# Attention kernel on one core: scores ahead of units in a stretch, a third GpSimd mask in macro 3, an earlier shift for macro 1, the first mask on ScalarE

## The chip, the core and the metric

The kernel runs on one core of one Trainium2 chip. The metric is device microseconds (us) of one execution. The engines are called by what they do: TensorE (PE in the rows; PEld is its weight load), VectorE (DVE), ScalarE (ACT), GpSimd (POOL) and SyncE (SP), which here only issues transfers.

## What is computed

A graph attention layer with a residual and a layer norm. 512 target rows, 512 neighbours, width 128, 8 heads of 16. The same 0/1 matrix `adj` is both the adjacency and the edge type.

```
msg = h_neigh[None, :, :] + E[edge_types]
q = (h_target @ Wq.T + bq).reshape(Bt, H, DH)
k = (msg @ Wk.T + bk).reshape(Bt, Bn, H, DH)
v = (msg @ Wv.T + bv).reshape(Bt, Bn, H, DH)
scores = jnp.einsum('bhd,bnhd->bhn', q, k) / np.sqrt(DH).astype(np.float32)
mask = adjacency[:, None, :] == 0
scores = jnp.where(mask, jnp.float32(-1000000000.0), scores)
attn = jax.nn.softmax(scores, axis=-1)
attn = jnp.where(mask, jnp.float32(0.0), attn)
out = jnp.einsum('bhn,bnhd->bhd', attn, v).reshape(Bt, d)
return out @ Wo.T + bo
...
x = _layernorm(x + _L0_gnn_ref(x, L0_gnn_h_neigh, adj, adj, ...), axis=-1)
```

Where the adjacency is 0 the probability is 0, so only edges of type 1 count, and the message is simply `h_neigh + E[1]` for all of them.

## The kernel before

The work is cut into 8 **macros** (m = 0 to 7). Macro m takes the 128 target rows of tile m // 2 and the four heads of half m % 2; the heads within it are g = 0 to 3. The instruction streams of the engines are written out by hand and tied by semaphores, so each engine does its list in the order of the code and a wait holds everything behind it on that engine.

A macro goes through these steps:

- **Units** on TensorE: q times k for one head, 128 rows by 512 neighbours, into one of the banks `ps_u`. For macros 0 and 1 this is `unit` in float32 (L572); from macro 2 on it is `split_unit`, three bfloat16 passes of 512 columns (L577).
- **Maxima** on VectorE: `unit_max` adds `mask_max` (0 or a large negative number) and takes the row maximum (L448). A maximum also frees the unit's bank. `unit_bank_free` is the wait of the unit that comes next into a bank.
- **Shift**: the maximum is brought into a spare row of q, so that the scores come out less their maximum. For macros 0, 1 and 7 this is `turn_peaks` on TensorE (L603) and `add_peaks` on VectorE (L460, semaphore `shifted`); for the others it is four small transfers from SP (semaphores `peak_in`).
- **Scores** on TensorE: k times shifted q for each head in four steps t of 128 columns, float32, transposed (L648). A head that no other engine masks is first masked by `mask_scores` on TensorE (L631), which adds `mask_t`.
- **Exponentials** on ScalarE (L323), heads in the order 2, 3, 0, 1 (`HEADS`).
- **Masks of probabilities**: `POOL_HEADS[m]` lists the heads that GpSimd multiplies by the adjacency (L282), `DVE_HEADS[m]` those that VectorE masks on their way out of the bank (L467).
- **Values** on TensorE: probabilities times v and a column of ones (L703), which wait for all four exponentials and all masks of the macro.

On TensorE the order is: units of macros 0 and 1, `turn_peaks(0)`, the v projection, `mask_scores(0)`, and then for p = 2 to 7 `stretch(p)`, `values(p - 3)` (from p = 3) and `mask_scores(p - 1)`. **A stretch** interleaves the units of macro p with the scores of macro p - 2: steps 0 to 2 hold the three passes of the units of heads 0 and 1, steps 0 to 3 the scores of heads 2 and 3, steps 3 to 6 the scores of heads 0 and 1, steps 4 to 6 the units of heads 2 and 3. After stretch 7 come the scores of macros 6 and 7, values 5 to 7, the output projection and the norm. Heads of a macro lie in different row groups of 32 rows of the array, where their matmuls run side by side.

Other names: `mask0_ready` is signalled when row tile 0 of `mask_max` is made (before on VectorE, L427), `mask_ready` for the further tiles, `mask_t_ready` for `mask_t`, which ScalarE makes from the transposed adjacency `adj_t`; `lo_ready` says that GpSimd has split q or k into bfloat16 parts; `x_bo` is x plus the output bias for two row tiles and is needed by the norm at the end (L500).

Of the kernel before, what the change touches and what calls it, by code (L numbers as in the profile page):

```python
# [13 lines left out]
P = 128  # L14
BT = BN = 512
D = 128
# [37 lines left out]

POOL_HEADS = [[3, 1], [3, 0], [2, 3], [2, 3], [2, 3], [2, 3, 1], [2, 3], [2]]
DVE_HEADS = [[], [1], [1], [1], [1], [], [0, 1], [0]]

# [9 lines left out]
def attention_kernel(nc, kin, qin, vin, bv, adj, adj_t, x, bo, out):  # L67
    with ExitStack() as ctx:
# [141 lines left out]
        def _(sp):  # L210
# [3 lines left out]
            def load_adj(i):  # L214
                sp.dma_start(adj_sb[:, i, :], adj_v[:, i, :]).then_inc(adj_in[i], 16)
# [6 lines left out]
            sp.dma_start(kin_sb[:, KH + HALF:KW1], kin[:, KH + HALF:KW1]).then_inc(kin_in[1], 16)  # L222
            sp.dma_start(adj_sb[:, 0, halves[0]], adj_v[:, 0, halves[0]]).then_inc(adj_in[0], 16)
            load_adj_t(0)
            load_adj(1)
            load_adj(2)
# [21 lines left out]
        def _(pool):  # L248
# [8 lines left out]
            def split(of, hi, lo, nth):  # L257
# [18 lines left out]
                                    ALU.add).then_inc(v_ready, 1)  # L276

            def mask_probs(m, g):
                pool.wait_ge(adj_t_in[m // 4], 16)
                pool.wait_ge(exped, QUAD * m + HEADS.index(g) + 1)  # L280
                p = probs[:, m, g, :, :].bitcast(I32)
                nc.gpsimd.tensor_tensor(p, p, adj_t_sb[:, :, tile(m // 2)], ALU.mult).then_inc(pool_masked, 1)  # L282

            for m in range(MACROS):
                for g in POOL_HEADS[m]:
                    mask_probs(m, g)
                if m == 2:

                    pool.wait_ge(x_in, 16)
                    pool.wait_ge(bo_in, 16)  # L290
                    nc.gpsimd.tensor_tensor(x_bo[:], x_rows[:],
                                            bo_sb[:].rearrange("p (o d) -> p o d", o=1).broadcast_to([P, 2, D]),
                                            ALU.add).then_inc(x_bo_ready, 1)

        @block.scalar
        def _(act):
# [44 lines left out]
            act.wait_ge(kin_in[1], 16)  # L341
            nc.scalar.activation(msg[:], h_t, ACT.Identity, bias=e_1).then_inc(msg_ready, 1)
            act.wait_ge(qin_in[0], 16)
            act.wait_ge(q_proj, 2)
# [57 lines left out]
        def _(dve):  # L402
# [8 lines left out]
            for g in range(QUAD):  # L411
# [13 lines left out]
                                    ALU.add).then_inc(k_dve, 1)  # L425
            dve.wait_ge(adj_in[0], 32)
            nc.vector.tensor_scalar(mask_max[:, 0, :], adj_sb[:, 0, :], 0.0, -BIG,  # L427
                                    ALU.is_equal, ALU.mult).then_inc(mask0_ready, 1)
            dve.wait_ge(e_proj, 1)
# [93 lines left out]
            unit_max(1, [1, 2, 3])  # L523
            unit_max(2, [0, 1, 2])
            add_peaks(1)
            unit_max(2, [3])
            for p in range(3, MACROS):
# [28 lines left out]
        def _(pe):  # L556
# [104 lines left out]
            def stretch(p):  # L661
                pe.wait_ge(lo_ready, 3 + p % 2)
                unit_bank_free(p, 0)
                unit_bank_free(p, 1)
                for step in range(3 + NT):
                    if step == 0:
                        split_unit(p, 0, 0)
                        split_unit(p, 1, 0)
                        shift_ready(p - 2)
                        banks_free(p - 2, [2, 3])  # L670
                    elif step < 3:
                        split_unit(p, 0, step)
                        split_unit(p, 1, step)
                    if step < NT:
                        score(p - 2, 2, step)
                        score(p - 2, 3, step)
                    if step == 3:
                        banks_free(p - 2, [0, 1])
# [178 lines left out]
```

## Time and profile before

| | |
|---|---|
| median of 3 runs | 51.05 us (49.92 to 51.46) |
| the profiled execution | 49.21 us, of which the span of the engines' work 47.2 us |
| TensorE busy | 41.0 us (87%) |
| VectorE busy | 34.9 us (74%) |
| ScalarE busy | 31.6 us (67%) |
| GpSimd busy | 29.7 us (63%) |
| granted TensorE clock | 1.0 in all slices |

The profile is one execution on this core. Its times count from the start of the span; 2.0 us of the execution lie outside the span. The profiled execution is shorter than each of the three runs, and 1.84 us below their median.

### The profile page before, as it was taken

To read this page: it belongs to the slowest core of one execution; us is meant where nothing else is said; L and a number is where in the kernel's file an instruction comes from. 1 tells how busy PE (TensorE), PEld (TensorE's weight loads), DVE (VectorE), ACT (ScalarE), POOL (GpSimd) and SP (SyncE) were. 2 spreads that over 40 slices of the span, in tenths; PEclk is the share of its full clock that TensorE was granted. 3 is DMA by queue.
4 is the path that set the end of the run, shared out by engine and by line. 5 is a ranking of instruction groups with operands and counts; after the bars stand their busy time and mean duration, and the time that the engine had idled before them with its cause. 6 is when DMAs were issued, how large, how long until landed. Compare 5 with 4: busy or idle time off the path is not lost.

```text
span 47.2 us, 1843 instructions
## 1 busy us (share of the span) xinstructions
PE 41.0 (87%) x709; PEld 30.4 (64%) x709; DVE 34.9 (74%) x117; ACT 31.6 (67%) x65; POOL 29.7 (63%) x35
## 2 busy tenths in 40 slices
PE   3999399999979878999999999999999999989000
PEld 1318377865949286788698698697857777866000
DVE  2506459975895989979999989999902986984930
ACT  0009925895052999988979959969549999438600
POOL 4800193599987299696999966948999994000000
PEclk9999999999999999999999999999999999999999
DMA  0399799999700001110010200110000000000051
GB/s 0 62 342 317 163 365 358 204 382 391 195 0 14 0 7 1 1 15 1 0 1 0 22 1 0 1 15 0 0 0 0 14 0 0 0 0 0 2 164 56
DMA packets 6647, 3.65 MB, mean 77 GB/s; under 512 B 3184, under 2 KB 6256, under 8 KB 6640
## 3 DMA queue, kind: packets, MB, share of 16 engines
q1 hardware_dynamic: 5776, 2.70, 21.3%
q10 hardware_dynamic: 864, 0.85, 6.6%
q8 instruction: 5, 0.08, 0.7%
q14 instruction: 2, 0.02, 0.1%
HBM read 3.28 MB, written 0.26 MB: 75 GB/s over the span
## 4 chain that ended last, share of the span: by engine, by line
PE 53%; DVE 6%; POOL 5%; issue 2%; ACT 2%; POOLq 0%; ACTq 0%
PE ps_s L648 16%; PE ps_u L703 11%; PE ps_u L577 7%; PE ps_s L703 7%; POOL probs L282 5%; PE ps_s L631 3%; ACT probs L323 2%; PE ps_u L717 2%; DVE y_sb L517 2%; PE ps_u L729 1%; PE ps_u L749 1%; DVE masked L448 1%; DVE stats L505 1%; PE ps_u L631 1%; PE ps_s L749 1%
## 5 line engine op out<-in xcount | busy, mean ns | idle before, releaser
L282 POOL TENSOR_TENSOR probs<-probs,adj_t_sb 128x512 int32<-128x512 int32 x16 | 20.0, 1278 | 3.8 <-ACT probs L323 3.8
L448 DVE CUSTOM_DVE_ANT_0 masked<-ps_u,mask_max 128x512 bf16<-128x512 f32 x32 | 20.5, 687 | 2.1 <-PE ps_u L572 0.8
L323 ACT ACTIVATE probs<-ps_s 128x512 f32<-128x512 f32 x23 | 12.1, 600 | 3.7 <-PE ps_s L648 3.7
L648 PE MATMUL ps_s<-q_sb,k_sb 32*128 32x128 f32 x160 | 9.2, 283 | 0.0
L648 PEld LDWEIGHTS ps_s<-q_sb,k_sb 32*128 32x128 f32 x160 | 8.2, 186 | 0.2 <-issue 0.2
L703 PE MATMUL ps_u<-probs,v_ones 128*32 128x128 f32 x160 | 5.4, 275 | 0.2 <-POOL probs L282 0.2
L577 PE MATMUL ps_u<-k_hi,q_hi 32*128 32x512 bf16 x24 | 4.7, 379 | 0.7 <-DVE peak L448 0.4
L703 PEld LDWEIGHTS ps_u<-probs,v_ones 128*32 128x32 f32 x160 | 4.1, 109 | 1.0 <-issue 0.7
L467 DVE SCALAR_TENSOR_TENSOR probs<-mask_t,ps_s 128x512 f32<-128x512 bf16 x6 | 4.0, 685 | 1.0 <-ACT ps_s L323 0.9
L577 PE MATMUL ps_u<-k_lo,q_hi 32*128 32x512 bf16 x24 | 4.6, 375 | 0.0
L577 PE MATMUL ps_u<-k_hi,q_lo 32*128 32x512 bf16 x24 | 4.6, 375 | 0.0
L648 PE MATMUL ps_s<-qs,k_sb 32*128 32x128 f32 x72 | 4.6, 282 | 0.0
L648 PEld LDWEIGHTS ps_s<-qs,k_sb 32*128 32x128 f32 x72 | 4.1, 186 | 0.5 <-DVE qs L460 0.4
L258 POOL CAST k_hi<-k_sb 128x512 bf16<-128x512 f32 x2 | 1.2, 610 | 4.7 <-ACT k_sb L338 3.4
L572 PE MATMUL ps_u<-k_sb,q_sb 32*128 32x256 f32 x32 | 3.2, 409 | 0.7 <-ACT k_sb L338 0.7
L305 ACT ACT_TABLE_LOAD x1 | 1.3, 1283 | 3.6 <-issue 3.6
L323 ACT ACTIVATE ps_s<-ps_s 128x512 f32<-128x512 f32 x6 | 3.5, 606 | 0.0
L559 PE MATMUL ps_u<-const-bfloat16-1.0 128*128 128x512 bf16 x6 | 2.7, 623 | 0.8 <-PEq L850 0.8
L703 PE MATMUL ps_s<-probs,v_ones 128*32 128x128 f32 x96 | 3.2, 275 | 0.1
L572 PEld LDWEIGHTS ps_u<-k_sb,q_sb 32*128 32x128 f32 x32 | 2.0, 183 | 1.3 <-issue 0.8
L577 PEld LDWEIGHTS ps_u<-k_hi,q_hi 32*128 32x128 bf16 x24 | 1.3, 92 | 2.4 <-issue 1.6
L703 PEld LDWEIGHTS ps_s<-probs,v_ones 128*32 128x32 f32 x96 | 2.5, 109 | 0.5 <-ACT probs L323 0.3
(98 smaller groups left out, 70.8 us busy)
## 6 DMA issues: line engine op xcount, KB each, us to landing
adj_t_sb<-adj_t SPq DMA_DIRECT2D x2, 512.0 KB, 7.7
adj_sb<-adj SPq DMA_DIRECT2D x3, 256.0 KB, 7.5
q_sb<-peak SPq DMA_DIRECT2D x20, 0.5 KB, 2.0
kin_sb<-kin ACTq DMA_DIRECT2D x1, 194.0 KB, 3.0
qin_sb<-qin ACTq DMA_DIRECT2D x1, 192.0 KB, 5.7
qin_sb<-qin SPq DMA_DIRECT2D x1, 129.5 KB, 2.7
kin_sb<-kin SPq DMA_DIRECT2D x1, 128.0 KB, 3.0
kin_sb<-kin ACTq DMA_DIRECT2D x1, 128.0 KB, 3.3
```

The lines of the kernel that those rows point to most:

```text
L258: nc.gpsimd.tensor_copy(hi, of).then_inc(hi_ready, 1)
L282: nc.gpsimd.tensor_tensor(p, p, adj_t_sb[:, :, tile(m // 2)], ALU.mult).then_inc(pool_masked, 1)
L305: nc.scalar.activation(one[:], zeros[:, 0:1], ACT.Exp).then_inc(tables_loaded, 1)
L323: nc.scalar.activation(to, s, ACT.Exp, scale=SCALE).then_inc(exped, 1)
L448: nc.vector.tensor_tensor_reduce(masked[:, g, :], bank_of(m, g)[:], mask_max[:, m // 2, :], 1.0, FLOOR, ALU.add, ALU.max, to).then_inc(uni ...
L467: nc.vector.scalar_tensor_tensor(probs[:, m, g, :, :], mask_t[:, :, tile(m // 2)], BIG, s, ALU.add, ALU.min).then_inc(dve_masked, 1)
L559: nc.tensor.matmul(ps_u[0][:], ones[:, 0:P], ones, start=True, stop=True)
L572: return nc.tensor.matmul(bank_of(m, g)[:, cols], q_sb[strip(g), m % 2, tile(m // 2)], k_sb[strip(g), m % 2, cols], start=True, stop=True)
L577: last = nc.tensor.matmul(bank_of(m, g)[:], q_part[strip(g), m % 2, tile(m // 2)], k_part[strip(g), m % 2, :], start=(n == 0), stop=(n == 2))
L631: nc.tensor.matmul(score_bank(m, g)[:], ident[:], mask_t[:, :, tile(m // 2)], start=True, stop=False, skip_group_check=True)
L648: last = nc.tensor.matmul(score_bank(m, g)[:, tile(t)], k_sb[strip(g), q, tile(t)], shifted_q[strip(g), :], start=not by_pe(m, g), stop=Tr ...
L703: last = nc.tensor.matmul(sum_of(m)[strip(g), :], v_ones[:, t, QUAD * q + g, :], probs[:, m, g, t, :], start=(t == 0), stop=(t == NT - 1))
```

## The change

Five edits, and two moves in the order of transfers and of GpSimd's work:

- In a stretch, each step issues the scores of heads 2 and 3 ahead of the unit passes of heads 0 and 1, and the waits for the units' banks stand behind the first scores.
- Macro 3's head 1 is masked by GpSimd and no longer by VectorE.
- `add_peaks(1)` comes after the second maximum of macro 2 and no longer after the third.
- Row tile 0 of `mask_max` is made by ScalarE and no longer by VectorE.
- `x_bo` is added ahead of all masks and no longer behind those of macro 2.
- SP loads `adj` tile 1 ahead of the first half of `adj_t`.

```diff
-POOL_HEADS = [[3, 1], [3, 0], [2, 3], [2, 3], [2, 3], [2, 3, 1], [2, 3], [2]]
-DVE_HEADS = [[], [1], [1], [1], [1], [], [0, 1], [0]]
+POOL_HEADS = [[3, 1], [3, 0], [2, 3], [2, 3, 1], [2, 3], [2, 3, 1], [2, 3], [2]]
+DVE_HEADS = [[], [1], [1], [], [1], [], [0, 1], [0]]
...
+            load_adj(1)
             load_adj_t(0)
-            load_adj(1)
             load_adj(2)
...
+            pool.wait_ge(x_in, 16)
+            pool.wait_ge(bo_in, 16)
+            nc.gpsimd.tensor_tensor(x_bo[:], x_rows[:],
+                                    bo_sb[:].rearrange("p (o d) -> p o d", o=1).broadcast_to([P, 2, D]),
+                                    ALU.add).then_inc(x_bo_ready, 1)
+
             def mask_probs(m, g):
...
-                if m == 2:
-
-                    pool.wait_ge(x_in, 16)
-                    pool.wait_ge(bo_in, 16)
-                    nc.gpsimd.tensor_tensor(x_bo[:], x_rows[:],
-                                            bo_sb[:].rearrange("p (o d) -> p o d", o=1).broadcast_to([P, 2, D]),
-                                            ALU.add).then_inc(x_bo_ready, 1)
...
             nc.scalar.activation(msg[:], h_t, ACT.Identity, bias=e_1).then_inc(msg_ready, 1)
+            act.wait_ge(adj_in[0], 32)
+            nc.scalar.activation(mask_max[:, 0, :], adj_sb[:, 0, :], ACT.Copy, bias=-BIG,
+                                 scale=BIG).then_inc(mask0_ready, 1)
...
-            dve.wait_ge(adj_in[0], 32)
-            nc.vector.tensor_scalar(mask_max[:, 0, :], adj_sb[:, 0, :], 0.0, -BIG,
-                                    ALU.is_equal, ALU.mult).then_inc(mask0_ready, 1)
...
-            unit_max(2, [0, 1, 2])
+            unit_max(2, [0, 1])
             add_peaks(1)
-            unit_max(2, [3])
+            unit_max(2, [2, 3])
...
             def stretch(p):
                 pe.wait_ge(lo_ready, 3 + p % 2)
-                unit_bank_free(p, 0)
-                unit_bank_free(p, 1)
+                shift_ready(p - 2)
+                banks_free(p - 2, [2, 3])
                 for step in range(3 + NT):
-                    if step == 0:
-                        split_unit(p, 0, 0)
-                        split_unit(p, 1, 0)
-                        shift_ready(p - 2)
-                        banks_free(p - 2, [2, 3])
-                    elif step < 3:
-                        split_unit(p, 0, step)
-                        split_unit(p, 1, step)
                     if step < NT:
                         score(p - 2, 2, step)
                         score(p - 2, 3, step)
+                    if step < 3:
+                        for g in (0, 1):
+                            if step == 0:
+                                unit_bank_free(p, g)
+                            split_unit(p, g, step)
```

On TensorE, at the start of stretch 2 (units of macro 2, scores of macro 0), the change reads so; `ps_u` rows are units, `ps_s` rows scores:

```order
-L577 MATMUL ps_u1<-k_hi,q_hi 128x512 [waits unit_maxed2,unit_maxed1,lo_ready]
-L577 MATMUL ps_u2<-k_hi,q_hi 128x512
-L648 MATMUL ps_s2<-qs,k_sb 128x128 [waits q_act,shifted]
-L648 MATMUL ps_s3<-qs,k_sb 128x128
...
+L648 MATMUL ps_s2<-qs,k_sb 128x128 [waits q_act,shifted,lo_ready]
+L648 MATMUL ps_s3<-qs,k_sb 128x128
+L577 MATMUL ps_u1<-k_hi,q_hi 128x512 [waits unit_maxed1]
+L577 MATMUL ps_u2<-k_hi,q_hi 128x512 [waits unit_maxed2]
+L648 MATMUL ps_s2<-qs,k_sb 128x128
```

The first scores no longer stand behind the two maxima, and only the second unit waits for the second of them; stretches 3 to 7 are changed in the same way.

On GpSimd, from the value tile on, with all 16 masks before and 17 after:

```order
 L273 TENSOR_TENSOR v_ones<-v_sb,bv_sb 128x32x16 [waits v_copied,bv_in]
-L282 TENSOR_TENSOR probs<-probs,adj_t_sb 128x512 [waits exped,adj_t_in0] x6
-L291 TENSOR_TENSOR x_bo<-x_rows,bo_sb 128x256 [waits bo_in,x_in]
-L282 TENSOR_TENSOR probs<-probs,adj_t_sb 128x512 [waits exped,adj_t_in0] x2
-L282 TENSOR_TENSOR probs<-probs,adj_t_sb 128x512 [waits exped,adj_t_in1] x8
+L281 TENSOR_TENSOR x_bo<-x_rows,bo_sb 128x256 [waits bo_in,x_in]
+L289 TENSOR_TENSOR probs<-probs,adj_t_sb 128x512 [waits exped,adj_t_in0] x9
+L289 TENSOR_TENSOR probs<-probs,adj_t_sb 128x512 [waits exped,adj_t_in1] x8
```

The bias sum moved from the seventh place to the first, and a third mask of macro 3 stands ahead of those of macro 4.

On VectorE, among the maxima of macro 2 (the `masked,peak` rows):

```order
 L448 ISA masked,peak<-ps_u2,mask_max 128x512 [waits unit_maxed1,unit_scored1]
 L448 ISA peak 128x1
+L460 TENSOR_TENSOR qs<-ps_u1,q_sb 128x128 [waits peak_turned,q_act]
 L448 ISA masked,peak<-ps_u3,mask_max 128x512 [waits unit_maxed2,unit_scored2]
 L448 ISA peak 128x1
-L460 TENSOR_TENSOR qs<-ps_u1,q_sb 128x128 [waits peak_turned,q_act]
```

The shift of macro 1 went from behind the third maximum to ahead of it.

## Rows read from the trace of the kernel before

**Rows 1.** The chain that ended last, by engine.

```profile
PE 53%; DVE 6%; POOL 5%; issue 2%; ACT 2%; POOLq 0%; ACTq 0%
```

**Rows 2.** The chain in order of time: start, length, engine, tile, line.

```profile
15.07 1.09 ACT probs L323 x2
...
16.30 0.89 POOL probs L282
...
17.52 1.28 POOL probs L282
...
18.94 1.08 PE ps_u L703 x32
...
38.23 0.10 issue
```

**Rows 3.** VectorE's timeline: start, length, line, form; in brackets idle before and its releaser.

```profile
6.39 1.43 DVE L427 TENSOR_SCALAR mask_max<-adj_sb 128x512 bf16<-128x512 int32 x1 [0.87 <-DMA adj_sb<-adj]
...
7.86 0.69 DVE L448 CUSTOM_DVE_ANT_0 masked<-ps_u,mask_max 128x512 bf16<-128x512 f32 x1
...
11.20 0.69 DVE L448 CUSTOM_DVE_ANT_0 masked<-ps_u,mask_max 128x512 bf16<-128x512 f32 x1 [0.80 <-PE ps_u L572]
...
12.07 0.29 DVE L460 TENSOR_TENSOR qs<-ps_s,q_sb 128x128 f32<-128x128 f32 x1 [0.17 <-PE ps_s L603]
...
23.67 0.68 DVE L467 SCALAR_TENSOR_TENSOR probs<-mask_t,ps_s 128x512 f32<-128x512 bf16 x1
...
26.91 0.68 DVE L467 SCALAR_TENSOR_TENSOR probs<-mask_t,ps_s 128x512 f32<-128x512 bf16 x1
```

**Rows 4.** ScalarE's timeline.

```profile
7.43 0.37 ACT L345 ACTIVATE q_sb<-ps_s,qin_sb 128x128 f32<-128x128 f32 x1 [1.20 <-PE ps_s L567]
...
10.62 0.62 ACT L315 ACTIVATE mask_t<-adj_t_sb 128x512 bf16<-128x512 int32 x1
...
24.61 1.59 ACT L323 ACTIVATE probs<-ps_s 128x512 f32<-128x512 f32 x3 [0.29 <-PE ps_s L648]
...
31.26 2.07 ACT L323 ACTIVATE probs<-ps_s 128x512 f32<-128x512 f32 x4 [0.38 <-PE ps_s L648]
```

**Rows 5.** GpSimd's timeline.

```profile
6.39 1.16 POOL L260 TENSOR_TENSOR k_lo<-k_sb,k_hi 128x512 bf16<-128x512 f32 x1
...
13.79 1.26 POOL L273 TENSOR_TENSOR v_ones<-v_sb,bv_sb 128x512 f32<-128x512 f32 x1 [0.23 <-ACT v_sb L360]
...
24.67 0.74 POOL L291 TENSOR_TENSOR x_bo<-x_rows,bo_sb 128x256 f32<-128x256 f32 x1
25.36 2.52 POOL L282 TENSOR_TENSOR probs<-probs,adj_t_sb 128x512 int32<-128x512 int32 x2
...
32.00 7.46 POOL L282 TENSOR_TENSOR probs<-probs,adj_t_sb 128x512 int32<-128x512 int32 x6 [0.72 <-ACT probs L323]
```

**Rows 6.** TensorE's timeline: units of macros 0 and 1, stretches, values.

```profile
5.77 1.15 PE L572 MATMUL ps_u<-k_sb,q_sb 32*128 32x256 f32 x16 [0.72 <-ACT k_sb L338]
...
9.52 2.05 PE L572 MATMUL ps_u<-k_sb,q_sb 32*128 32x256 f32 x16
...
23.42 0.39 PE L577 MATMUL ps_u<-k_hi,q_hi 32*128 32x512 bf16 x2
...
25.50 1.08 PE L703 MATMUL ps_u<-probs,v_ones 128*32 128x128 f32 x32
...
26.84 0.39 PE L577 MATMUL ps_u<-k_hi,q_hi 32*128 32x512 bf16 x2
...
28.73 1.08 PE L703 MATMUL ps_u<-probs,v_ones 128*32 128x128 f32 x32
```

**Rows 7.** SP's issues of `adj_t` half 0 and of `adj` tiles 1, 2.

```profile
2.10 0.43 SPq L219 DMA_DIRECT2D adj_t_sb<-adj_t  x1
2.58 0.98 SPq L215 DMA_DIRECT2D adj_sb<-adj  x2
```

**Rows 8.** Transfers issued from 2.05 to 2.5 us: KB, us to landing.

```profile
adj_t_sb<-adj_t SPq DMA_DIRECT2D x1, 512.0 KB, 6.9
```

## The prediction

> **What bounds the kernel now.** I read the chain that ended last first: more than half of the span is TensorE [rows 1]. In order of time it has two parts. Up to 18.94 us it runs over several engines: exponentials of macro 0 at 15.07, GpSimd's two masks of macro 0 at 16.30 and 17.52, and only then the values of macro 0 [rows 2]. From there TensorE goes from stretch to values to stretch with hardly a gap until the tail; at 38.23 there is one more gap, and it is GpSimd again [rows 2]: six masks stand there in one unbroken row from 32.00 to 39.46 [rows 5], the fifth ends at 32.00 + 5 x 1.24 = 38.2, and values of macro 6 start behind it. So there are three places to price: the start, where a chain over all engines decides; the steady part, where a stretch on TensorE lasts as long as its waits make it; and GpSimd's list, which is released by the first exponential of macro 5.
>
> For the steady part, compare two stretches: 23.42 to 25.50 is 2.08 us, 26.84 to 28.73 is 1.89 [rows 6]. In both, the scores of heads 0 and 1 need the bank that VectorE's mask of the macro before leaves, and that mask ends at 24.35 and at 27.59 [rows 3], each time 1.15 us before the values start. VectorE is late there by 0.1 to 0.3 us.
>
> **First mask on ScalarE.** VectorE's mask of tile 0 starts at 6.39, when `adj` lands, and takes 1.43 us; the first maximum starts at 7.86 [rows 3]. On ScalarE an int32 tile of the same size costs 0.62, as the mask at 10.62 does [rows 4]. ScalarE then stands idle for 1.20 us until 7.43 [rows 4], so 6.39 to 7.02 is covered; if `adj` landed later than 6.8, `q_sb` would slip. The units are done at 5.77 + 1.15 = 6.92 [rows 6]. The first maximum starts at about 7.08: **0.78 us earlier**.
>
> The 1.43 us is long for such a tile, and beside it GpSimd's `k_lo` runs from 6.39 to 7.55 [rows 3, 5]. The Trainium skill (SBUF — State Buffer, Who interferes with whom) says that a VectorE `tensor_scalar` in a two-port mode and a GpSimd instruction exclude each other for the whole instruction, while ScalarE waits for nobody. By that rule the mask waited until 7.55 and ran 0.27 us, and the move to ScalarE can't bring the wait back. The same section says that a VectorE instruction with at most one SBUF input, outside those modes, does not contend with GpSimd: the maxima (one input in PSUM) stand at 0.69 both at 7.86, beside `k_lo`, and at 11.20.
>
> **What that does to the start.** TensorE's units of macro 1 take 2.05 us against 1.15 for the same 16 passes of macro 0 [rows 6]: head 3 waits for the last maximum of macro 0, and the second halves of all heads stand behind it. With the maxima 0.78 earlier, head 3's first half starts near 9.68 in place of 10.45, the heads 0 to 2 are done near 10.65, the first maximum of macro 1 starts at 10.70 in place of 11.20 and `turn_peaks(0)` is 0.78 earlier, so that `add_peaks(0)` (12.07 before) comes at 11.31 [rows 3]. From there the maxima are 0.76 earlier. `mask_scores(0)` comes to 12.1 and needs `mask_t`. Its transfer `adj_t` is issued at 2.10 and lands 6.9 us later, at 9.0 [rows 7, 8]; behind 256 KB more, and issued 0.48 later, I put it at 10.1 (bounds 9.5 to 11.2), and ScalarE reads it at 10.62 [rows 4]. Cost nothing; from a landing at 11.5 on it would cost. That `adj` tile 1 is there sooner gains nothing either: ScalarE reaches it just ahead of 10.62.
>
> **Scores ahead of units.** In stretch 2 the first scores start behind `mask_scores(0)` at 12.6, but step 1 stands behind the wait for the second unit's bank, near 12.87. So the gain is not the whole wait, only the first step. Exponentials of macro 0 start near 13.95 in place of 15.07 [rows 2]: 1.1 earlier. In the steady stretches no maximum is waited for at the start of a stretch, so there the order gains nothing. Its cost I take as nothing: weights for units and scores of different row groups are loaded side by side. Bounds 0 and 0.2 us per stretch (a rival, below).
>
> **`x_bo` and GpSimd at the start.** `v_ones` started at 13.79 after 0.23 idle [rows 5]; with v earlier it starts at 13.55 and ends at 14.8. `x_bo` costs 0.74 [rows 5] and now stands there: to 15.5. The second exponential would release the first mask at 15.18 (16.30 - 1.12), so `x_bo` costs 0.3 of the 1.1: the masks run from 15.45 and the values of macro 0 start at 18.94 - 0.85 = 18.09. TensorE would come to them at about 17.9. **Gain here 0.85 us**; with `x_bo` hidden it would be at most 1.05.
>
> **Earlier shift of macro 1.** It lets the first scores of stretch 3 start sooner, but the second unit there still needs the third maximum, which the shift now delays by its own 0.29. TensorE gains 0.7 in place of 0.78 at that point; both are covered by GpSimd's masks and by ScalarE, which has two mask tiles to make before the exponentials of macro 1. Worth 0 (bounds -0.1 and 0.1).
>
> **Steady part to macro 3.** Nothing in stretches 4 and 5 changes but the start, so values of macro 2 go from 25.50 to 24.65, exponentials of macro 3 from 24.61 to 23.76.
>
> **Third mask on GpSimd.** VectorE loses 0.68 at 26.91 [rows 3], and stretch 6 no longer waits for it: about 0.1 (bounds 0 and 0.2). GpSimd gains a mask. It starts a macro 0.74 after the exponential of head 2 (31.26 to 32.00) [rows 4, 5], `x_bo` is out of its way, and three masks take 1.24 + 1.24 + 1.28 = 3.76 (two: 2.52) [rows 5]. So: 23.76 + 0.74 + 3.76 = 28.26, and 0.14 later, as at 17.52 + 1.28 to 18.94 [rows 2], the values of macro 3: **28.40**. Before they started at 28.73 [rows 6]; TensorE now comes to them at 28.73 - 0.85 - 0.1 = 27.8. It waits 0.6 us, and behind that wait are `mask_scores(5)` and stretch 7 with all that follows. Of 0.85 gained, **0.33 is left**.
>
> **After it.** VectorE is early in stretch 7, which could gain 0.1 to 0.2 there. But the exponentials of macro 5 start with that stretch's first scores, 0.33 earlier, and GpSimd's unbroken six masks follow them: the fifth ends at 38.22 - 0.33 = 37.9 and values of macro 6 stand behind it. Nothing more is gained. The tail is unchanged.
>
> **Sum.** Span 47.2 - 0.33 = 46.9, execution 49.21 - 0.33 = 48.9 us. The three runs' median is 1.84 higher; the same 0.33 taken from it gives 51.05 - 0.33 = **50.7 us**.
>
> **Rivals.**
> 1. *The third mask is covered.* If TensorE came to the values of macro 3 no sooner than GpSimd (its stretches 4 to 6 longer than I take, or the masks released sooner), then 0.85 + 0.1 = 0.95 would go through to macro 5 and the six masks: 50.1 us. For it: VectorE gets 0.68 us free just there. Against it: three masks from 24.50 cannot end before 28.2. With more at the start as well (1.05 + 0.1 there, 0.1 to 0.2 in stretch 7) it would be 1.2 us: 49.85.
> 2. *The start gives little.* If another wait takes the place of the one removed (the q projections on TensorE to 9.52, ScalarE's two mask tiles ahead of macro 1), 0.2 us is left, and the third mask then costs nearly 0.6 - 0.1 at macro 3: 51.05 - 0.2 + 0.5 = 51.35. For it: the start crosses all engines, and 0.85 rests on six waits moving together.
> 3. *Scores ahead of units make the units late (slower).* If the array takes weights strictly in order, both passes of the first scores go ahead of the units, about 0.2 us in each of 6 stretches, in front of VectorE, whose maxima and masks then hold the scores of heads 0 and 1. Six times 0.2 is 1.2: 50.7 + 1.2 = 51.9, and slower by 2% if the start gives nothing too. The place is the first step of a stretch; it decides from 0.1 us each. Against it: at 23.42 units and scores start together, with neither held by the other [rows 6].
> 4. *`adj_t` is late.* Landing at 12.8 in place of 10.1 would hold `mask_scores(0)` by 1.3 and end at 51.8 to 52.2.
> The Trainium skill (Perfetto Trace Analysis, Optimizing Scalar/DVE Operations) warns that moving work between VectorE and GpSimd might not help, since they share an SBUF read port. If it held for the maxima, the third mask would also stretch one or two of them; they stand at 0.69 with GpSimd at work or not, so I give that no chance of its own.
>
> **How the numbers follow.** My forecast (0.2 to 0.5 us gained) has a chance of 0.47. Rival 1 has 0.27, of which 0.13 is its stronger form; rival 2 has 0.16, rival 3 0.07, rival 4 0.03. Two per cent, about what a measurement here can tell from no change, is 1.0 us: faster takes the stronger form of rival 1 and a little of its rest, 0.15; slower takes rival 4 and half of rival 3, 0.07; within 2% 0.78. The range leaves out the far half of rival 1's stronger form, and rivals 3 and 4: 49.9 to 51.6.
>
> **What the profile after would show.** First maximum at 7.1; the first mask of macro 0 on GpSimd at 15.45, straight behind `x_bo`; values of macro 0 at 18.1. GpSimd's three masks of macro 3 in a row to 28.3, and an idle TensorE of about 0.6 us released by them. Values of macro 6 released by GpSimd near 38.0. The prediction is wrong if the maxima don't start by 7.3, if the gap ahead of the values of macro 3 isn't there, or if a stretch is longer than its counterpart before.

## The result, and the profile after

The changed kernel took 49.72 us (median of 20 runs, 49.20 to 51.41) against 49.65 us (20 runs, 48.76 to 51.46) of the kernel before. The ratio is 1.0099, with a 95% interval of 1.0063 to 1.0135: **slower by 1.0%, about 0.5 us**. Runs that lie more than 1.5% above the fastest of their kernel stay out of the ratio but are in the medians, which is why the medians lie closer together; the traces of e0, e7, e10, e11 and e13, used further down, are of such executions. The forecast was 0.33 us of gain, 50.7 us with a range of 49.9 to 51.6. The spans of the two profiled executions are 47.7 and 47.2 us, so the same 0.5 us can be looked for in the traces.

VectorE at the start, after the change (start, length, line, form; in brackets idle and releaser):

```profile
7.66 0.69 DVE L448 CUSTOM_DVE_ANT_0 masked<-ps_u,mask_max 128x512 bf16<-128x512 f32 x1 [1.76 <-ACT mask_max L344]
...
10.99 0.69 DVE L448 CUSTOM_DVE_ANT_0 masked<-ps_u,mask_max 128x512 bf16<-128x512 f32 x1 [0.80 <-PE ps_u L572]
...
19.87 0.68 DVE L467 SCALAR_TENSOR_TENSOR probs<-mask_t,ps_s 128x512 f32<-128x512 bf16 x1
```

The last row is VectorE's mask of macro 1. In the trace before it is this one:

```profile
20.25 0.69 DVE L467 SCALAR_TENSOR_TENSOR probs<-mask_t,ps_s 128x512 f32<-128x512 bf16 x1
```

ScalarE: the two masks it makes, and exponentials of macros 0 and 3.

```profile
7.00 0.63 ACT L344 ACTIVATE mask_max<-adj_sb 128x512 bf16<-128x512 int32 x1 [0.76 <-DMA adj_sb<-adj]
...
11.43 0.63 ACT L315 ACTIVATE mask_t<-adj_t_sb 128x512 bf16<-128x512 int32 x1 [0.65 <-DMA adj_t_sb<-adj_t]
14.46 2.07 ACT L323 ACTIVATE probs<-ps_s 128x512 f32<-128x512 f32 x4 [1.01 <-PE ps_s L648]
...
24.45 2.07 ACT L323 ACTIVATE probs<-ps_s 128x512 f32<-128x512 f32 x4 [0.71 <-PE ps_s L648]
```

The first mask has the predicted length, 0.63, but `adj` had landed at 7.00 in place of 6.39 [rows 3], so the first maximum is only 0.20 earlier than in the trace before. `adj_t` landed at 11.4, behind the forecast of 10.1 and its upper bound of 11.2.

GpSimd from `x_bo` on:

```profile
14.93 0.73 POOL L281 TENSOR_TENSOR x_bo<-x_rows,bo_sb 128x256 f32<-128x256 f32 x1
15.69 2.50 POOL L289 TENSOR_TENSOR probs<-probs,adj_t_sb 128x512 int32<-128x512 int32 x2
...
25.19 6.20 POOL L289 TENSOR_TENSOR probs<-probs,adj_t_sb 128x512 int32<-128x512 int32 x5 [1.09 <-ACT probs L323]
32.44 7.45 POOL L289 TENSOR_TENSOR probs<-probs,adj_t_sb 128x512 int32<-128x512 int32 x6 [1.05 <-ACT probs L323]
```

Two blocks answer to [rows 5]. The block from 25.19 has five masks (three of macro 3, two of macro 4) where two stood; the third ends at 25.19 + 2 x 1.24 + 1.28 = 28.95. The block of six is there as before, 0.44 later.

TensorE:

```profile
5.76 1.15 PE L572 MATMUL ps_u<-k_sb,q_sb 32*128 32x256 f32 x16 [0.41 <-ACT k_sb L338]
...
9.58 1.80 PE L572 MATMUL ps_u<-k_sb,q_sb 32*128 32x256 f32 x16
...
22.71 0.39 PE L631 MATMUL ps_s<-mask_t,ident 128*128 128x512 bf16 x1
23.29 0.38 PE L648 MATMUL ps_s<-q_sb,k_sb 32*128 32x128 f32 x2 [0.18 <-issue]
...
25.03 1.08 PE L700 MATMUL ps_u<-probs,v_ones 128*32 128x128 f32 x32
...
26.40 0.38 PE L648 MATMUL ps_s<-q_sb,k_sb 32*128 32x128 f32 x2
...
29.18 1.08 PE L700 MATMUL ps_u<-probs,v_ones 128*32 128x128 f32 x32 [0.97 <-ACT probs L323]
```

Stretch 6, which starts at 26.40, is over at 28.2, and then TensorE stands idle for 0.97 us. The row names ScalarE, but the exponentials of macro 3 end at 24.45 + 2.07 = 26.5. What ends last ahead of 29.18 is GpSimd's third mask, at 28.95, 0.23 earlier. Before, the values started at 28.73 [rows 6] behind two masks that had ended at 25.36 + 2.52 = 27.88 [rows 5].

So the two traces can be set side by side by where the difference stood (us, before against after, and the forecast):

```
                              before  forecast  after   after - before
first maximum                   7.86    7.08     7.66      -0.20
first maximum of macro 1       11.20   10.70    10.99      -0.21
values of macro 0              18.94   18.09    18.33      -0.61
values of macro 1              22.08     -      21.70      -0.38
exponentials of macro 3        24.61   23.76    24.45      -0.16
values of macro 3              28.73   28.40    29.18      +0.45
last y_sb ends                 45.28   44.95    45.72      +0.44
```

Of the 0.85 forecast for the start, 0.61 was there at the values of macro 0, 0.38 at those of macro 1 and 0.16 at the exponentials of macro 3. Between the exponentials of macro 3 and its values 0.61 was lost (forecast 0.52). From there to the end nothing changed.

### The profile page after: what moved, and what is told of

It is laid out like the page before. It is cut to its first block, busy times and chain, and to the rows that moved or that the text cites. A ratio compares the mean times of both kernels' runs of the same rounds, so it can differ in the third digit from the quotient of the medians.

```text
span 47.7 us, 1841 instructions
## 1 busy us (share of the span) xinstructions
PE 41.0 (86%) x709; PEld 30.0 (63%) x709; DVE 32.8 (69%) x115; ACT 32.3 (68%) x66; POOL 31.0 (65%) x36
## 4 chain that ended last, share of the span: by engine, by line
PE 59%; ACT 15%; DVE 10%; ACTq 6%; issue 5%; DVEq 0%
PE ps_s L648 14%; PE ps_u L700 11%; ACT probs L323 8%; PE ps_u L572 6%; PE ps_u L577 6%; PE ps_s L700 4%; DVE masked L448 4%; PE ps_s L567 4%; PE ps_s L631 3%; ACT L305 3%; PE ps_u L714 2%; PE ps_s L787 2%; ACT ps_s L323 2%; PE ps_s L562 2%; DVE y_sb L517 2%
## 5 line engine op out<-in xcount | busy, mean ns | idle before, releaser
L289 POOL TENSOR_TENSOR probs<-probs,adj_t_sb 128x512 int32<-128x512 int32 x17 | 21.2, 1278 | 3.1 <-ACT probs L323 3.0
L323 ACT ACTIVATE probs<-ps_s 128x512 f32<-128x512 f32 x24 | 12.6, 600 | 3.6 <-PE ps_s L648 3.5
L648 PE MATMUL ps_s<-q_sb,k_sb 32*128 32x128 f32 x160 | 8.5, 280 | 0.2 <-issue 0.2
L648 PE MATMUL ps_s<-qs,k_sb 32*128 32x128 f32 x72 | 5.3, 280 | 0.2 <-ACT probs L323 0.2
L648 PEld LDWEIGHTS ps_s<-qs,k_sb 32*128 32x128 f32 x72 | 4.6, 186 | 1.3 <-issue 0.9
L577 PE MATMUL ps_u<-k_hi,q_hi 32*128 32x512 bf16 x24 | 5.3, 379 | 0.1
L467 DVE SCALAR_TENSOR_TENSOR probs<-mask_t,ps_s 128x512 f32<-128x512 bf16 x5 | 3.3, 684 | 0.9 <-ACT ps_s L323 0.9
L315 ACT ACTIVATE mask_t<-adj_t_sb 128x512 bf16<-128x512 int32 x4 | 2.5, 630 | 0.6 <-DMA adj_t_sb<-adj_t 0.6
L323 ACT ACTIVATE ps_s<-ps_s 128x512 f32<-128x512 f32 x5 | 2.9, 606 | 0.0
L631 PE MATMUL ps_s<-mask_t,ident 128*128 128x512 bf16 x7 | 2.5, 387 | 0.0
```

Of the source, the lines that this page charges most:

```text
L315: nc.scalar.activation(mask_t[:, :, tile(i)], adj_t_sb[:, :, tile(i)], ACT.Copy, bias=-BIG, scale=BIG).then_inc(mask_t_ready[i], 1)
L323: nc.scalar.activation(to, s, ACT.Exp, scale=SCALE).then_inc(exped, 1)
L467: nc.vector.scalar_tensor_tensor(probs[:, m, g, :, :], mask_t[:, :, tile(m // 2)], BIG, s, ALU.add, ALU.min).then_inc(dve_masked, 1)
L577: last = nc.tensor.matmul(bank_of(m, g)[:], q_part[strip(g), m % 2, tile(m // 2)], k_part[strip(g), m % 2, :], start=(n == 0), stop=(n == 2))
L631: nc.tensor.matmul(score_bank(m, g)[:], ident[:], mask_t[:, :, tile(m // 2)], start=True, stop=False, skip_group_check=True)
L648: last = nc.tensor.matmul(score_bank(m, g)[:, tile(t)], k_sb[strip(g), q, tile(t)], shifted_q[strip(g), :], start=not by_pe(m, g), stop=Tr ...
```

## The experiments

A table first, since most experiments are read by it. It has for each trace the start of the first maximum counted from the start of the units, then three segments between landmarks (us; max 1 is the first maximum of macro 1, exp 3 and values 3 the start of the exponentials and of the values of macro 3). The labels are those of the experiments below.

```
                        units-> | max 1-> | exp 3-> | values 3->
                        max 0   | exp 3   | values 3| last y_sb
before                   2.09     13.42     4.12      16.55
after                    1.89     13.45     4.73      16.54
e0_before_again          2.24     13.52     4.00      16.53
e1_two_masks             1.37     13.11     4.23      16.57
e2_third_mask_alone      1.50     13.17     4.74      16.54
e3_old_shift             1.28     13.11     4.73      16.53
e4_old_loads             1.29     13.12     4.73      16.52
e5_mask0_on_scalar       1.37     13.23     4.12      16.54
e6_scores_first_alone    1.37     13.13     4.08      16.53
e7_mask0_and_scores      2.24     13.29     4.10      16.53
e8_mask0_behind_split    2.78     13.75     4.00      16.53
e9_mask0_beside_split    2.75     13.75     4.00      16.53
e10_before_third         2.24     13.19     4.10      16.52
e11_after_again          2.52     13.32     4.73      16.52
e12_head_unmasked        1.37     13.21     3.92      16.61
e13_split_behind_mask    1.63     13.20     4.09      16.60
e14_behind_mask_scores   1.43     13.16     4.08      16.53
```

### The third mask

**e1_two_masks**: the changed kernel, with macro 3's head 1 masked by VectorE as before.

```diff
-POOL_HEADS = [[3, 1], [3, 0], [2, 3], [2, 3, 1], [2, 3], [2, 3, 1], [2, 3], [2]]
-DVE_HEADS = [[], [1], [1], [], [1], [], [0, 1], [0]]
+POOL_HEADS = [[3, 1], [3, 0], [2, 3], [2, 3], [2, 3], [2, 3, 1], [2, 3], [2]]
+DVE_HEADS = [[], [1], [1], [1], [1], [], [0, 1], [0]]
```

> The changed kernel with macro 3's head 1 masked by VectorE again, all else kept. Theory G (GpSimd's third mask of macro 3 holds the values of macro 3, 0.97 us idle on TensorE ahead of 29.18): the gap goes, VectorE's mask comes back at about 26.8, values of macro 3 start at 28.6 to 28.7, and the time is 0.1 to 0.3 us below the kernel before, ratio 0.994 to 0.998. Rival S (the new order of scores and units makes stretches longer): the gap goes but the ratio stays at 1.005 to 1.01.

Measured: 49.35 us against 49.36, ratio 0.998 (0.9894 to 1.0067). The slowdown isn't seen any more with this one table entry changed: 0.9980 / 1.0099 is 1.2% less than the change, 0.6 us, though e1's interval just reaches that of the change. The trace tells more. GpSimd and TensorE:

```profile
24.95 2.51 POOL L289 TENSOR_TENSOR probs<-probs,adj_t_sb 128x512 int32<-128x512 int32 x2 [0.66 <-ACT probs L323]
...
28.45 1.08 PE L700 MATMUL ps_u<-probs,v_ones 128*32 128x128 f32 x32
```

The masks end at 24.95 + 2.51 = 27.46, and TensorE comes to the values 1.0 us later without a gap.

**e2_third_mask_alone**: the kernel before with the third mask and nothing else (the edit of e1 the other way).

> The kernel before with only the third GpSimd mask of macro 3 in place of VectorE's. Theory G: masks of macro 3 run 25.4 to 29.1, values of macro 3 start at 29.2 in place of 28.73, everything behind is 0.5 us later: ratio 1.009 to 1.011. Rival (VectorE's relief of 0.68 us pays for it in stretch 7): ratio 0.998 to 1.003.

Measured: 49.88 us against 49.36, ratio 1.0185 (1.0088 to 1.0281), slower, and by more than was expected.

```profile
25.21 6.20 POOL L282 TENSOR_TENSOR probs<-probs,adj_t_sb 128x512 int32<-128x512 int32 x5
...
29.20 1.08 PE L703 MATMUL ps_u<-probs,v_ones 128*32 128x128 f32 x32 [0.71 <-ACT probs L323]
```

The same block of five, and a gap of 0.71 us, without any other edit. In the table every trace with the third mask has 4.73 or 4.74 us from the exponentials of macro 3 to its values (five traces), and those with two masks have 4.00 to 4.23. This is shown from both sides.

**e12_head_unmasked**: does it help VectorE to lose that mask, if GpSimd doesn't take it? It is the kernel before with head 1 of macro 3 masked by no engine, so it leaves a part of the computation out.

```diff
-DVE_HEADS = [[], [1], [1], [1], [1], [], [0, 1], [0]]
+DVE_HEADS = [[], [1], [1], [], [1], [], [0, 1], [0]]
+UNMASKED = [(3, 1)]
...
-    return g not in POOL_HEADS[m] and g not in DVE_HEADS[m]
+    return g not in POOL_HEADS[m] and g not in DVE_HEADS[m] and (m, g) not in UNMASKED
```

> The kernel before with head 1 of macro 3 masked by no engine (its probabilities stay unmasked: part of the computation is left out), so that VectorE is relieved and GpSimd has no third mask. Theory G: the relief alone is worth 0.1 to 0.3 us (stretches 6 and 7 no longer wait for VectorE), ratio 0.994 to 0.999, so the third mask costs its 0.5 to 0.9 us by GpSimd's list alone. Rival V (VectorE is what bounds the steady part): 0.5 us or more, ratio 0.990 or less.

Measured: 49.24 us against 49.66 by the medians, but a ratio of 1.008 (1.0013 to 1.0148). The two point to different sides, so the times settle only that there is no large gain. In the trace the segment to the values is 3.92 us and the one after it 16.61, together 20.53; in the traces with two masks the two together are 20.53 to 20.80. So the relief of VectorE is worth between nothing and 0.3 us there. The forecast's 0.1 lies in between but isn't shown; the price of 0.6 is.

### The first mask

**e5_mask0_on_scalar**: the kernel before with the first mask on ScalarE.

```diff
+            act.wait_ge(adj_in[0], 32)
+            nc.scalar.activation(mask_max[:, 0, :], adj_sb[:, 0, :], ACT.Copy, bias=-BIG,
+                                 scale=BIG).then_inc(mask0_ready, 1)
...
-            dve.wait_ge(adj_in[0], 32)
-            nc.vector.tensor_scalar(mask_max[:, 0, :], adj_sb[:, 0, :], 0.0, -BIG,
-                                    ALU.is_equal, ALU.mult).then_inc(mask0_ready, 1)
```

> The kernel before with only the first mask moved from VectorE to ScalarE. Theory A (the prediction's first step, counted from the start of the units of macro 0): the first maximum starts 1.3 us behind the units in place of 2.1, and 0.6 to 0.8 us of it reaches the values of macro 0 and everything behind them: ratio 0.984 to 0.990. Rival P (stretch 5 waits for the transfers of macro 3's maxima or VectorE's mask, so that the start's gain is spent by then): values of macro 0 0.6 to 0.8 earlier, but ratio 0.995 to 1.000.

Measured: 49.0 us against 49.13, ratio 0.997 (0.9923 to 1.0017). The forecast's gain isn't there. VectorE's row says what the first maximum waits for now:

```profile
7.39 0.69 DVE L448 CUSTOM_DVE_ANT_0 masked<-ps_u,mask_max 128x512 bf16<-128x512 f32 x1 [0.87 <-PE ps_u L572]
```

It waits for its unit, 1.37 us behind the start of the units, and not for the mask. This edit alone can't start it sooner.

**e6_scores_first_alone**: the kernel before with the new order in a stretch, the first mask still on VectorE. The edit is that of `stretch` in the change.

> The kernel before with only the new order of a stretch (scores of heads 2 and 3 ahead of the unit passes). Theory N (no cost in a steady stretch, a little gain where maxima are waited for): stretches 4 to 7 as long as before (1.8 to 2.1 us), ratio 0.996 to 1.001. Rival S (units made late by up to 0.2 us in each stretch): maxima of macros 4 to 7 start 1.05 us or more behind their stretch in place of 0.85 to 0.95, ratio 1.005 to 1.02.

Measured: 49.02 us against 49.13, ratio 0.9959 (0.991 to 1.0008). This was meant for the order, but its trace is the one that explains e5. VectorE, then GpSimd:

```profile
6.39 0.42 DVE L427 TENSOR_SCALAR mask_max<-adj_sb 128x512 bf16<-128x512 int32 x1
...
7.41 0.69 DVE L448 CUSTOM_DVE_ANT_0 masked<-ps_u,mask_max 128x512 bf16<-128x512 f32 x1 [0.53 <-PE ps_u L572]
```

```profile
6.62 0.66 POOL L258 CAST k_hi<-k_sb 128x512 bf16<-128x512 f32 x1 [4.30 <-DVE k_sb L424]
7.36 1.15 POOL L260 TENSOR_TENSOR k_lo<-k_sb,k_hi 128x512 bf16<-128x512 f32 x1
```

The same mask, at the same 6.39, takes 0.42 us and not 1.43 [rows 3]. GpSimd's `k_lo` starts at 7.36, when the mask is long done; in the trace before it started at 6.39 too [rows 5]. With the mask on VectorE the first maximum is again 1.37 us behind the units and waits for them.

What made `k_lo` later is TensorE's first projection of k, which `k_sb` and so `k_hi` and `k_lo` wait for. The row of the trace before, then that of e6:

```profile
3.83 1.11 PE L562 MATMUL ps_s<-kin_sb 128*128 128x257 f32 x4
```

```profile
3.96 1.92 PE L562 MATMUL ps_s<-kin_sb 128*128 128x257 f32 x4
```

**e7_mask0_and_scores**: both edits together on the kernel before.

> The kernel before with both of these: first mask on ScalarE and scores first; no third mask, old shift, old loads, x_bo in its old place. Theory A: 0.8 to 0.9 us at the values of macro 0 and 0.6 to 0.9 at the end, ratio 0.982 to 0.990. Rival P: ratio 0.995 to 1.000.

Measured: 48.95 us against 49.13, ratio 0.9988 (0.995 to 1.0025): no more than each alone.

**e8_mask0_behind_split**: the late mask made on purpose. VectorE waits for the whole of `k_lo` first.

```diff
+            dve.wait_ge(lo_ready, 1)
             nc.vector.tensor_scalar(mask_max[:, 0, :], adj_sb[:, 0, :], 0.0, -BIG,
```

> The kernel before with VectorE's first mask made to wait until GpSimd's k_lo is done (one more wait, lo_ready), so that the first maximum starts about 2.1 us behind the units of macro 0 in every execution, as it did in the recorded one of before. Theory B (in most executions of before the first mask takes 0.4 us and is out of the way, and the recorded one was an exception): slower than before by what 0.7 us at the first maximum is worth, ratio 1.008 to 1.014. Rival A' (the late first maximum is the usual case in before): ratio 0.998 to 1.003.

Measured: 50.56 us against 49.54, ratio 1.033 (1.0259 to 1.0401).

```profile
8.64 0.43 DVE L428 TENSOR_SCALAR mask_max<-adj_sb 128x512 bf16<-128x512 int32 x1 [2.09 <-POOL k_lo L260]
...
9.11 0.69 DVE L449 CUSTOM_DVE_ANT_0 masked<-ps_u,mask_max 128x512 bf16<-128x512 f32 x1
```

The first maximum is 2.78 us behind the units, 1.4 more than in e5 and e6, where 0.7 more was meant, and so the time lies above the expected 1.008 to 1.014: 3.3% is 1.6 us. A late first maximum is paid about one to one at the end. The recorded execution of before says the same against e5: its first maximum is 0.72 later behind the units (2.09 against 1.37), and so is the end of its last `y_sb` (39.51 against 38.79, counted from there too). So the start matters; in the usual execution the edit had nothing to take away there.

**e9_mask0_beside_split**: the mask waits for `hi_ready`, so it starts together with `k_lo`.

```diff
+            dve.wait_ge(hi_ready, 1)
             nc.vector.tensor_scalar(mask_max[:, 0, :], adj_sb[:, 0, :], 0.0, -BIG,
```

> The kernel before with VectorE's first mask made to wait for the end of GpSimd's k_hi, so that it starts together with k_lo. Theory L (the two exclude each other): either the mask lasts 1.4 us, or it lasts 0.4 and k_lo starts behind it or ends 0.3 later. Rival (the 1.43 us came of something else): the mask lasts 0.4 to 0.7 with k_lo running beside it for its usual 1.16 us.

One run, 50.41 us. Both engines in its trace:

```profile
7.42 1.16 POOL L260 TENSOR_TENSOR k_lo<-k_sb,k_hi 128x512 bf16<-128x512 f32 x1
7.44 1.42 DVE L428 TENSOR_SCALAR mask_max<-adj_sb 128x512 bf16<-128x512 int32 x1 [0.86 <-POOL k_hi L258]
```

The 1.43 us of the trace before came back as 1.42: started 0.02 behind GpSimd's two-input operation, the mask ended 0.28 after it. In e8, with GpSimd idle, the same mask took 0.43.

**e0_before_again, e10_before_third**: the kernel before, unchanged, for more traces of it.

> The kernel before, unchanged, as a second execution with a trace and to see what the comparison says of no change. Expected of every theory: ratio 1.00 within 0.01. The trace shows how far the start (when the first operands land and the units of macro 0 start, 5.77 in the profile before) moves from one execution to the next; if it is 0.3 us or more, single traces are to be compared from the start of the units on, and not from the start of the span.

> The kernel before, unchanged, for a third trace. Theory B: units of macro 0 start at 6.0 to 6.2, the first mask takes 0.4 us, the first maximum starts 1.4 us behind the units and values of macro 0 12.3 to 12.6 behind them. Rival A': first maximum 2.1 and values 13.2 behind the units.

e0: 49.5 us (6 runs); e10: one run, 50.78. Their masks, the row of e10 first, then that of e2, which has VectorE's mask as well:

```profile
6.67 0.42 DVE L427 TENSOR_SCALAR mask_max<-adj_sb 128x512 bf16<-128x512 int32 x1
```

```profile
6.62 0.61 POOL L258 CAST k_hi<-k_sb 128x512 bf16<-128x512 f32 x1 [4.30 <-DVE k_sb L424]
...
6.79 0.71 DVE L427 TENSOR_SCALAR mask_max<-adj_sb 128x512 bf16<-128x512 int32 x1 [0.31 <-DMA adj_sb<-adj]
```

e0 has 0.43. Of six traces in which nothing forces VectorE's mask, five show 0.42 to 0.71 and only the one that the prediction was made from shows 1.43. In e0 and e10 the first maximum is nevertheless 2.24 us behind the start of the units, since the units themselves took 2.09 (1.15 in [rows 6]):

```profile
6.31 2.09 PE L572 MATMUL ps_u<-k_sb,q_sb 32*128 32x256 f32 x16
```

**e13_split_behind_mask, e14_behind_mask_scores**: if the block were worth removing, `k_lo` could wait for the mask. e13 is the kernel before with that wait, e14 has the new order in a stretch as well.

```diff
                 pool.wait_ge(hi_ready, nth)
+                if nth == 1:
+                    pool.wait_ge(mask0_ready, 1)
```

> The kernel before with one more wait: GpSimd's k_lo waits until VectorE's first mask is done, so neither can block the other. Theory B (the block of 1.0 us in the recorded execution is an exception): ratio 0.997 to 1.002. Rival A' (it is the usual case, and costs 0.7 us each time): ratio 0.984 to 0.990.

> The same wait together with the new order of a stretch, all else as before. Theory B: ratio 0.994 to 0.999, the same as the new order alone (0.996), so no version that is clearly faster. Rival A': ratio 0.980 to 0.988.

Measured: 49.62 and 49.2 us against 49.66, ratios 1.0014 (0.9934 to 1.0094) and 1.0002 (0.9917 to 1.0086). Taking the block away without moving the mask is worth nothing that can be measured either, and e13's interval leaves out the 0.984 to 0.990 expected if the block were the usual case. No version was found that is clearly faster than the kernel before.

### The other edits

**e3_old_shift**: the changed kernel with `add_peaks(1)` behind the third maximum again.

```diff
-            unit_max(2, [0, 1])
+            unit_max(2, [0, 1, 2])
             add_peaks(1)
-            unit_max(2, [2, 3])
+            unit_max(2, [3])
```

> The changed kernel with add_peaks(1) behind the third maximum of macro 2 again. Theory D (the shift put ahead of the third maximum delays it by 0.3 us, and with it the second unit of macro 3, its maxima, their transfers to q and stretch 5): second unit of stretch 3 at about 16.45 in place of 16.65, stretch 5 0.2 us earlier, ratio to before 1.005 to 1.007. Rival (the place of the shift is worth nothing, as the prediction had it): 1.009 to 1.011.

Measured: 49.48 us against 49.36, ratio 1.011 (1.0031 to 1.0189), as the change itself. The place of the shift isn't shown to matter.

**e4_old_loads**: the changed kernel with `adj_t` loaded ahead of `adj` tile 1 again.

```diff
+            load_adj_t(0)
             load_adj(1)
-            load_adj_t(0)
             load_adj(2)
```

> The changed kernel with the first half of adj_t loaded ahead of adj tile 1 again. Theory L (the 256 KB of adj tile 1 issued right behind adj tile 0 make its last part land at 7.0 in place of 6.4 and adj_t at 11.4 in place of 9.0): adj tile 0 lands at 6.4, the first maximum starts at 7.1 in place of 7.66, stretch 5 0.2 to 0.4 us earlier, ratio to before 1.002 to 1.006. Rival (the late landing is scatter of one execution): landing anywhere from 6.4 to 7.0, ratio 1.009 to 1.011.

Measured: 49.67 us against 49.36, ratio 1.0158 (1.0073 to 1.0243). No gain from the old order. Its first maximum stands at 7.37 and still its values of macro 3 at 28.76, with 4.73 us between exponentials and values.

**e11_after_again**: the changed kernel, unchanged.

> The changed kernel, unchanged, for a second trace and a second comparison. Expected: values of macro 3 22.7 us behind the start of the units of macro 0, as in the two variants with old shift and old loads (recorded: 23.4), and ratio 1.008 to 1.014. If the late landing of adj (7.0) in the recorded execution is usual and not scatter, then 23.2 to 23.5 again.

Measured: 49.84 us against 49.54, ratio 1.012 (1.006 to 1.018). `adj` was late again, and here the row of the values names GpSimd:

```profile
7.77 0.63 ACT L344 ACTIVATE mask_max<-adj_sb 128x512 bf16<-128x512 int32 x1 [1.39 <-DMA adj_sb<-adj]
...
29.81 1.08 PE L700 MATMUL ps_u<-probs,v_ones 128*32 128x128 f32 x32 [0.88 <-POOL probs L289]
```

The values stand 23.9 us behind the units (29.81 - 5.91), later than was expected, since `adj` landed 0.8 later still.

## Why the prediction was wrong

The forecast was a gain of 0.33 us, and the change costs 0.5. The measured 49.72 also lies below the range of 49.9 to 51.6: the forecast started from the median of three runs, 51.05, where twenty runs give 49.65. Two steps of the sum failed, both in the 0.85 us; the price of the third mask nearly held.

**The first step that failed is the first mask on ScalarE**, "0.78 us earlier". Its arithmetic used the 1.43 us of [rows 3] as the mask's usual price. In that execution 1.0 us of it was a wait for GpSimd's `k_lo`, which had started within 0.01 us; in five other traces the mask took 0.42 to 0.71 (e0, e2, e6, e10, e12). Then the first maximum waits for its unit on either engine, 1.37 behind the units in e5 and in e6. Against such executions moving the mask gains nothing that e5 (0.997, 0.9923 to 1.0017) or, from the other side, e13 could measure.

The Trainium skill (SBUF — State Buffer, Who interferes with whom) says that a VectorE `tensor_scalar` in a two-port mode and a GpSimd instruction exclude each other for as long as one of them runs. e9 agrees: 1.42 us, ending 0.28 behind `k_lo`. The prediction read the cause of the 1.43 rightly by it. It didn't draw the other half: such a wait exists only if GpSimd's instruction starts first, and that differs between executions. Where the first projection of k is short (1.03 to 1.19 us: before, after, e11) `k_lo` starts at 6.39 to 6.76; in the other fourteen traces it takes 1.70 to 1.92, and `k_lo` starts at 7.24 or later. In the five traces above `adj` released the mask at 6.39 to 6.82, so it was over or running by then.

One row was misread on the way: the maximum at 7.86 doesn't run beside `k_lo`, which ends at 7.55. What the prediction concluded holds all the same: the maximum at 9.09 in the trace before, beside GpSimd's cast from 8.83 to 9.44, takes 0.69.

Against the recorded execution of before, which did have the wait, the move was still worth something. It gave 0.20 in place of 0.78, since `adj` landed at 7.00 in place of 6.39. The forecast covered `adj` only by its effect on `q_sb`, and not by its effect on the first maximum.

**The second step that failed is the steady part to macro 3**, where nothing was to change but the start. The exponentials of macro 0 came 0.61 earlier where 1.1 was forecast, the values of macro 0 0.61 where 0.85 was. Of these 0.61, only 0.16 reached the exponentials of macro 3. The new order moves exponentials forward, but not the maxima: in e6 the values of macro 0 stand 12.13 us behind the start of the units, in e5 with the old order 12.45, while the maxima of macro 3 start 11.22 and 11.17 behind it. Two things hang on those maxima.

- VectorE's mask of macro 1 comes behind them. It ends at 20.55 in place of 20.94, 0.39 earlier, and the values of macro 1 start 1.15 behind it (1.14 before). So stretch 4 lasts 2.04 us (19.66 to 21.70) where it lasted 1.81 (20.27 to 22.08).
- The shift of macro 3 is four transfers of their results. The last one landed at 23.20, against 23.25 before. Stretch 5 started 0.09 later, at 23.29, which is 0.58 behind the last `mask_scores` (22.71), where stretch 6 started 0.32 behind its own (26.08 to 26.40). The exponentials of macro 3, which release GpSimd's masks, start with it.

The profile puts the idle time ahead of 23.29 down to issue. In e0, e8 and e9, where these transfers were late too, it names them for the first scores of stretch 5; this is the group on e0's page:

```profile
L648 PEld LDWEIGHTS ps_s<-q_sb,k_sb 32*128 32x128 f32 x160 | 7.9, 186 | 0.5 <-DMA q_sb<-peak 0.3
```

All this is read from traces; no experiment removed one of these two waits. From the first maximum of macro 1 to the exponentials of macro 3, five traces with the new order have 13.11 to 13.16 us (e1, e3, e4, e6, e14) and five with the old order 13.17 to 13.23 (e2, e5, e10, e12, e13); the other seven are longer in both orders, 13.29 to 13.45 (after, e7, e11) and 13.42 to 13.75 (before, e0, e8, e9). So the new order gained less than 0.1 us there, if anything. In the times, e6's 0.9959 is at most a small gain, its interval just reaching no change.

**`x_bo`.** Forecast: it holds the first mask by 0.3. In the changed kernel's trace it ends at 15.66 and the masks start at 15.69, when the second exponential would have released them too (14.46 + 1.23, which is the 16.30 - 15.07 of [rows 2]). So this term was too large as well: the hold costs at most a few hundredths in that trace.

**Third mask.** The mechanism held, and the size nearly: 4.64 us forecast from exponentials to values (28.40 - 23.76), 4.73 measured, an idle TensorE behind GpSimd's third mask, and all of it carried to the end (16.52 to 16.61 us from those values to the last `y_sb` in each of the 17 traces). The forecast set this price against a gain of 0.85. With a gain near nothing left, the price is the result: 0.6 us by e1, 1.85% by e2, 1.0% for the whole change.

**Rivals.** Rival 2, that the start gives little and the third mask then shows, is what happened. Its price, 0.3 us above the median, compares with 0.5 measured; its reason (another wait takes the place) was right in kind, but the waits are others than it named: the first maximum's for its unit, then those for VectorE's mask of macro 1 and for the transfers. It had a chance of 0.16. Rival 1 is refuted by the gap at 28.2. Rival 3 (units late by the new order, at a price of 1.2 us) is refuted by e6; the one longer stretch, the fourth, starts earlier by more than it is longer. Rival 4 is refuted too, though `adj_t` was later than its forecast: `mask_t` was made by 12.06, and TensorE comes to `mask_scores(0)` only at 12.65. Of the signs that were to show the prediction wrong, two came: the first maximum at 7.66 and not by 7.3, and a stretch longer than its counterpart.

**What stays open.** How often an execution of the kernel before has the wait of 1.0 us was seen only in six traces. Why the first projection of k is short in some executions isn't known. Whether the new load order delays `adj` tile 0 isn't settled: its second half landed 4.0 to 5.6 us after its issue in thirteen traces of the old order, and 4.2, 4.8, 5.3 and 6.1 in four of the new. e12's times contradict each other.

## What to carry to other kernels

Before a move is credited with an operation's duration, look whether a second operation of the same form, or a second trace, shows that duration. A long one may be a wait for a neighbour that this execution happened to have, and then the move saves it only there.

For an engine that works off a list, add its release and all its operations and set the sum against the time at which the consumer arrives: 0.74 + 3.76 us was forecast from the release to the third mask's end, and 28.95 - 24.45 = 4.50 was measured. Relief of an engine that doesn't bound the stretch (0 to 0.3 here) doesn't pay for an operation on the one that does (0.6).

A gain on one engine passes on only as far as the slowest of the chains that meet again. Here the values of macro 0 came 0.61 earlier, but the maxima of macro 3 only 0.24 (17.66 to 17.42) and the last of their transfers 0.05, and these decide when the next stretches start and end.

## What the hardware showed unexpectedly

- **Who starts first decides.** VectorE's int32 to bfloat16 mask of 128x512 takes 0.43 us with GpSimd idle (e8), 1.42 started 0.02 behind GpSimd's `k_lo` (e9), and 0.71 started 0.17 behind GpSimd's cast `k_hi` (e2), where it ends 0.27 after the cast. It works the other way as well. In e12 the mask started 0.03 ahead of the cast, and the cast took 0.86 in place of 0.61:

```profile
6.82 0.43 DVE L428 TENSOR_SCALAR mask_max<-adj_sb 128x512 bf16<-128x512 int32 x1
...
6.85 0.86 POOL L259 CAST k_hi<-k_sb 128x512 bf16<-128x512 f32 x1 [4.53 <-DVE k_sb L425]
```

- **The start scatters.** The first maximum of macro 1 starts between 10.9 and 12.9 us over 17 traces, while the segment from the values of macro 3 to the last `y_sb` stays within 0.1. The last `y_sb` ends between 44.7 and 47.0, so most of the difference between these executions was made by then, and edits worth 0.2 us at the start can't be told from it in single traces.
- **Two paces at one granted clock.** The units of macro 0 take 1.15 us in the trace before and 2.09 in e0, e7 and e10; their matmuls take 374 and 629 ns (medians of before and e10). The first projection of k takes 1.11 us in before and 1.92 in e6. The profile shows a granted clock of 1.0, the upper of its two levels, in all these stretches, so a pace has to be read from the rows themselves.
- **Small transfers.** The 0.5 KB transfer of a row of q that landed last ahead of stretch 5 took 3.2 us from issue to landing, where the median of all twenty is 2.0.
